# Attention's PV product in 64x64 tiles of TensorE: one PSUM bank for the values of both heads, one for the sums

### What does this kernel compute?

```python
# x: (32, 2048, 1024) float32; 16 heads of 64
def attn(x):                              # called with layernorm(x)
    qkv = einsum("bsd,ed->bse", x, W_qkv) # split in q, k, v of 16 heads
    q, k = rope(q), rope(k)
    scores = einsum("bhqd,bhkd->bhqk", q, k) / 8
    scores = where(tril, scores, -inf)
    out = einsum("bhqk,bhkd->bhqd", softmax(scores), v)
    return einsum("bsd,ed->bse", out, W_o)
x = x + attn(layernorm(x))
# feed-forward: one expert of 8 per sequence, picked from the mean over the
# sequence of z = layernorm(x)
h = relu(z @ W_down[idx] + b_down[idx])
x = x + (h @ W_up[idx] + b_up[idx]) * gate
```

### Which lines change?

V is stored without the ones, which become one 128x64 tile `ones_b`. A turn of PV is now four matmuls with 64x64 weights: for each head (column half) and each key half (row half), either V into the bank of values (4) or the ones into the bank of sums (5), the other one in the second turn. A group's end is one copy of bank 4 to `nrm` and one transposition of bank 5 straight from PSUM, then one reciprocal and one transposition of it. `PT` has ten buffers, four of them and the gathered expert weights (`wug`, `wdg`) in memory of their own, so that the waits on `s_sel` and those of the loads of x on PV go. The planner has other estimates and limits, models GpSimd, and charges `FENCE` where no burst stands ahead of a second turn.

```diff
--- before.py
+++ after.py
@@ -22,7 +22,7 @@
 NCORES = 8
 DC = D // 128
 NPAIR = NH // 2
-VW = 192 * NPAIR
+VW = 128 * NPAIR
 
 PERM64 = []
 for _blk in range(2):
@@ -33,10 +33,11 @@
 
 
 def plan_attention(steps, npair, nqb, npt):
-    SLOT, EXP0, LATE, MASK = 512, 240, 900, 3300
-    COPY, REST, QKEV, YEV = 3230, 7200, 6700, 3300
-    MAXP, PVMAX, RDY, HOLD, SPAN = 4, 3, 100, 2, 234
-    LAGMAX, FORCE, AHEAD = 5, 3, 0
+    SLOT, EXP0, LATE, FENCE = 512, 240, 900, 285
+    COPY, REST, TILE, HALF = 3300, 2600, 3350, 1650
+    MASK, ROPE, NORM = 970, 3030, 3000
+    MAXP, PVMAX, RDY, HOLD, SPAN = 6, 2, 100, 2, 236
+    LAGMAX, FORCE, AHEAD = 7, 2, 8
     ns = len(steps)
 
     def width(i):
@@ -59,8 +60,8 @@
     work = [0]
     for i in range(ns):
         work.append(work[-1] + EXP0 + 4 * width(i))
-    pe = act = dve = free = ready = 0
-    exp_end, usable, read = {}, {}, {}
+    pe = act = dve = pool = free = ready = 0
+    exp_end, usable, read, tile_end, rest_end = {}, {}, {}, {}, {}
     nxt = cur = pos = did = it = 0
     prev, rest = [], None
     firsts, proj, ends, border, rests = [], [], {}, {}, {}
@@ -75,8 +76,16 @@
                 begin = max(begin, read[it - npt] + LATE)
             act = begin + EXP0 + 4 * width(it)
             exp_end[it] = act
-            usable[it] = act + (MASK if diag(it) else 200)
+            usable[it] = act + 200
             until = act - width(min(it + 1, ns - 1)) - LATE
+        if 1 <= it <= ns and diag(it - 1):
+            pool = max(pool, exp_end[it - 1] + 300) + MASK
+            usable[it - 1] = pool + 200
+        for k in range(4):
+            if it - 2 - k in tile_end:
+                pool = max(pool, tile_end[it - 2 - k][k // 2] + 200) + ROPE
+        if it - 3 in rest_end:
+            pool = max(pool, rest_end[it - 3] + 200) + NORM
         burst = ended = None
         near = (HOLD and nxt < ns and not any(last(x) for x in prev)
                 and any(last(x) for x in range(nxt, min(nxt + HOLD, ns))))
@@ -103,6 +112,8 @@
                     cur += 1
                     pos = 0
         done = None
+        if prev and not burst:
+            pe += FENCE
         for k in prev:
             pe += width(k)
             read[k] = pe
@@ -113,13 +124,17 @@
             if rest is not None:
                 dve += REST
                 rests[it].append((rest[0], True))
+                rest_end[it] = dve
             dve = max(dve, done[1] + LATE) + COPY
             free = dve + 300
             border[it] = done[0]
             rest = (done[0], it)
         if ended:
-            dve = max(dve, ended[1] + LATE) + (QKEV if ended[0] == "P" else YEV)
+            step = TILE if ended[0] == "P" else HALF
+            dve = max(dve, ended[1] + LATE) + 2 * step
             ready = dve + 300
+            if ended[0] == "P":
+                tile_end[it] = (dve - step, dve)
         elif rest is not None and rest[1] < it:
             left = 99
             if cur < len(items):
@@ -160,7 +176,7 @@
     NG = NPAIR * NQB
     TPP = 2 * NQB
     NTIL = NPAIR * TPP
-    NPT = 8
+    NPT = 10
     assert NT == 16 and NQB == 4
     ITEMS, FIRSTS, PROJ, ENDS, BORDER, RESTS = plan_attention(STEPS, NPAIR, NQB, NPT)
     NIT = len(FIRSTS)
@@ -227,9 +243,10 @@
     aT = sb("aT", [128, DC * S], BF16)
     vsb_at = top[0]
     vsb = sb("vsb", [128, NT * VW], BF16)
+    spare = top[0]
+    top[0] += 16384
     ropeA = sb("ropeA_s", [128, S], F32)
     ropeB = sb("ropeB_s", [128, S], F32)
-    xa_at = top[0]
     xa = [sb(f"xa{i}", [128, D], F32) for i in range(2)]
     xr = [sb(f"xr{i}", [128, D], F32) for i in range(2)]
     u1b_at = top[0]
@@ -275,15 +292,15 @@
     wo = at("wob", [128, DC * D], BF16, Er)
     wdsel = at("wdsel", [128, DC * HE], BF16, Er + 8192)
     PT = [at(f"PT{i}", [128, 1024], BF16, Fr + 2048 * i) for i in range(6)]
-    PT += [at(f"PT{6 + i}", [128, 1024], BF16, xa_at + 2048 * i) for i in range(2)]
-    pvy = at("pvy", [128, 512], F32, xa_at + 4096)
+    PT += [at(f"PT{6 + i}", [128, 1024], BF16, spare + 2048 * i) for i in range(4)]
     nrm = [at(f"nrm{i}", [128, 512], F32, Fr + 12288 + 2048 * i) for i in range(2)]
     rb = [at(f"rb{i}", [128, 512], F32, Fr + 16384 + 2048 * i) for i in range(2)]
     xa += [at(f"xa{2 + i}", [128, D], F32, Fr + 4096 * i) for i in range(2)]
     t32 = [at(f"t32_{i}", [128, D], F32, Fr + 8192 + 4096 * i) for i in range(2)]
     acc = at("acc", [128, D], F32, Fr + 16384)
-    wug = at("wug", [65, D + 4], F32, Fr + 8192)
-    wdg = at("wdg", [128, DC * HE], F32, Fr + 8192 + 4608)
+    wug = at("wug", [65, D + 4], F32, spare + 8192)
+    wdg = at("wdg", [128, DC * HE], F32, spare + 8192 + 4608)
+    ones_b = at("ones_b", [128, 64], BF16, spare + 8192 + 4608 + 2048)
     assert Fr + 20480 <= nc.sbuf_usable_end, (Fr + 20480, nc.sbuf_usable_end)
 
     ps = nc.alloc_psum_tensor("ps", [128, 4096], F32)
@@ -312,8 +329,8 @@
     s_bn, s_st1, s_ln1, s_rs1, s_u1, s_tr, s_u1T, s_vmm, s_vev = (
         sem(n) for n in ("bn_a", "stats1", "ln1", "rstd1", "u1", "tr", "u1T", "vmm", "vev"))
     s_qk, s_qkev, s_rmul, s_rope = (sem(n) for n in ("qk_mm", "qk_ev", "rope_mul", "rope"))
-    s_s, s_exp, s_msk, s_pvf, s_pv, s_pvev, s_sum, s_rc, s_rb, s_norm, s_half = (
-        sem(n) for n in ("s_mm", "exp", "mask", "pv_first", "pv_second", "pv_ev", "l_sum", "l_rcp",
+    s_s, s_exp, s_msk, s_pvf, s_pv, s_pvev, s_rc, s_rb, s_norm, s_half = (
+        sem(n) for n in ("s_mm", "exp", "mask", "pv_first", "pv_second", "pv_ev", "l_rcp",
                          "l_rb", "norm", "proj_half"))
     s_womm, s_x1, s_bn2, s_st2, s_ln2, s_rs2, s_t, s_zb, s_acc, s_ztr, s_zT = (
         sem(n) for n in ("wo_mm", "x1", "bn_b", "stats2", "ln2", "rstd2", "t32", "zb", "acc",
@@ -413,37 +430,35 @@
                                start=True, stop=True)
             ins.then_inc(s_s, 1)
 
+        def pv_rows(i, I, turn):
+            p, qb, j = STEPS[i]
+            sg = max(0, j - 4 * qb) * 128
+            for h in range(2):
+                for k in range(2):
+                    r = slice(64 * k, 64 * k + 64)
+                    total = k ^ FLIP[i] ^ turn
+                    v = j * VW + p * 128 + 64 * h
+                    ins = e.matmul(bank(4 + total)[64 * h:64 * h + 64, sg:512],
+                                   ones_b[r, :] if total else vsb[r, v:v + 64],
+                                   PT[I % NPT][r, 512 * h + sg:512 * h + 512],
+                                   start=(j == 0 and turn == 0), stop=(last(i) and turn == 1),
+                                   skip_group_check=True)
+            return ins
+
         def pv_first(s, i):
-            p, qb, j = STEPS[i]
+            j = STEPS[i][2]
             I = s * NS + i
-            sg = max(0, j - 4 * qb) * 128
             e.wait_ge(s_exp, I + 1)
             if diag(i):
                 e.wait_ge(s_msk, s * NDIAG + DIAG_AT[i] + 1)
             if j == 0 and I > 0:
                 e.wait_ge(s_pvev, 2 * group(s, i))
-            for k in range(2):
-                h = k ^ FLIP[i]
-                r = slice(64 * k, 64 * k + 64)
-                e.matmul(bank(4 + h)[:, sg:512],
-                         vsb[r, j * VW + p * 192 + 64 * h:j * VW + p * 192 + 64 * h + 128],
-                         PT[I % NPT][r, 512 * h + sg:512 * h + 512],
-                         start=(j == 0), stop=False,
-                         skip_group_check=True).then_inc(s_pvf, 1)
+            pv_rows(i, I, 0).then_inc(s_pvf, 1)
 
         def pv_second(s, i, ready):
-            p, qb, j = STEPS[i]
             I = s * NS + i
-            sg = max(0, j - 4 * qb) * 128
-            e.wait_ge(s_pvf, 2 * (s * NS + ready + 1))
-            for k in range(2):
-                h = k ^ FLIP[i] ^ 1
-                r = slice(64 * k, 64 * k + 64)
-                e.matmul(bank(4 + h)[:, sg:512],
-                         vsb[r, j * VW + p * 192 + 64 * h:j * VW + p * 192 + 64 * h + 128],
-                         PT[I % NPT][r, 512 * h + sg:512 * h + 512],
-                         start=False, stop=last(i),
-                         skip_group_check=True).then_inc(s_pv, 1)
+            e.wait_ge(s_pvf, s * NS + ready + 1)
+            pv_rows(i, I, 1).then_inc(s_pv, 1)
 
         def banks_free(s, n):
             e.wait_ge(s_qkev, s * NTIL + TPP + 2 * NPROJ[n])
@@ -654,10 +669,7 @@
         def vev(n):
             t = n % NT
             e.wait_ge(s_vmm, n + 1)
-            dst = (vsb[:, t * VW:(t + 1) * VW].rearrange("p (g b c) -> p g b c", b=3, c=64)
-                   [:, :, 0:3:2, :])
-            src = bank(2 * (n % 2), 2).rearrange("p (g b c) -> p g b c", b=2, c=64)
-            e.copy(dst, src).then_inc(s_vev, 1)
+            e.copy(vsb[:, t * VW:(t + 1) * VW], bank(2 * (n % 2), 2)).then_inc(s_vev, 1)
 
         def rstd2(n):
             e.wait_ge(s_st2, n + 1)
@@ -724,11 +736,9 @@
                 sg = max(0, j - 4 * qb) * 128
                 e.wait_ge(s_s, I + 1)
                 if I >= NPT:
```

(28 more changed lines are left out.)

### What did one profiled run look like?

The page is one execution under the profiler, slowest core; times in us unless marked ns, Lnnn a source line. Parts: engine busy times, 40 slices in busy tenths (PEclk is TensorE's granted clock), DMA queues, the critical chain, the costliest instruction groups (busy, mean ns, idle before and its releaser), DMA issues.

```text
span 2243.7 us, 50358 instructions; the slowest of 8 cores (2217.7 to 2243.7 us)
## 1 busy us (share of the span) xinstructions
PE 1985.4 (88%) x15144; PEld 995.0 (44%) x15144; DVE 1417.3 (63%) x2640; ACT 1359.2 (61%) x1755; POOL 1201.9 (54%) x1300
## 2 busy tenths in 40 slices
PE   3989999988988999999897999998989799999895
PEld 1434444444434444444443444443444344444342
DVE  4546666569546666767845657664874557666584
ACT  1267777765327777775424777777442577777561
POOL 0166676635146767664406676764421676766361
PEclk9999999999999999999999999998999999999995
DMA  8101000086501122149620222116841122121704
GB/s 190 57 11 20 11 11 11 16 211 202 146 10 48 55 61 58 58 98 268 186 80 15 63 54 71 49 58 166 253 136 57 29 57 68 49 67 39 226 1 159
DMA packets 52650, 192.16 MB, mean 86 GB/s; under 512 B 6446, under 2 KB 6574, under 8 KB 52146
## 3 DMA queue, kind: packets, MB, share of 16 engines
q1 hardware_dynamic: 42482, 153.27, 19.7%
q0 software_dynamic: 9920, 35.68, 9.7%
HBM read 163.75 MB, written 58.72 MB: 99 GB/s over the span
## 4 chain that ended last, share of the span: by engine, by line
PE 58%; DVE 12%; issue 10%; POOL 8%; ACT 7%; DMA 3%; DVEq 0%; SPq 0%; ACTq 0%; POOLq 0%
PE ps L472 18%; PE ps L410 9%; PE ps L382 8%; PE ps L442 8%; PE ps L428 8%; ACT PT L734 7%; POOL qks L1017 4%; DVE xu L819 3%; POOL PT L1033 2%; DVE st6b L825 2%; DVE st6b L826 2%; PE ps L510 2%; DVE t L839 1%; PE ps L360 1%; PE ps L562 1%
## 5 line engine op out<-in xcount | busy, mean ns | idle before, releaser
L734 ACT ACTIVATE PT<-ps 128x1024 bf16<-128x1024 f32 (+3 forms) x1280 | 1096.7, 895 | 435.5 <-PE ps L410 325.9
L428 PE MATMUL ps<-PT,vsb 64*128 64x512 bf16 (+3 forms) x2560 | 426.0, 349 | 88.4 <-POOL PT L1033 48.0
L472 PE MATMUL ps<-uT,wqkb 64*128 64x512 bf16 x3584 | 481.2, 382 | 18.8 <-DVE t1b L786 17.1
L1017 POOL TENSOR_TENSOR qks<-qks,ropeB_s 128x512 f32<-128x512 f32 x256 | 328.8, 1285 | 176.5 <-DVE t1b L786 176.5
L442 PE MATMUL ps<-PT,vsb 64*128 64x512 bf16 (+3 forms) x2560 | 404.1, 349 | 7.0 <-PE ps L428 2.6
L1039 POOL TENSOR_TENSOR aT<-nrm,rb 128x512 bf16<-128x512 f32 x128 | 162.9, 1272 | 290.3 <-DVE rb L810 289.1
L1033 POOL TENSOR_SCALAR_AFFINE_SELECT PT<-PT 128x256 bf16<-128x256 bf16 x512 | 204.9, 408 | 176.8 <-ACT PT L734 176.0
L472 PEld LDWEIGHTS ps<-uT,wqkb 64*128 64x128 bf16 x3584 | 192.9, 95 | 193.4 <-issue 66.8
L410 PE MATMUL ps<-qk1q,qk1k 64*128 64x512 bf16 (+3 forms) x1280 | 235.7, 352 | 20.9 <-ACT PT L734 16.7
L796 DVE COPY nrm<-ps 128x512 f32<-128x512 f32 x128 | 87.7, 685 | 255.9 <-PE ps L442 255.9
L428 PEld LDWEIGHTS ps<-PT,vsb 64*128 64x128 bf16 x2560 | 156.8, 93 | 199.5 <-issue 127.0
(11 more groups left out here) (104 smaller groups left out, 2169.4 us busy)
## 6 DMA issues: line engine op xcount, KB each, us to landing
xa<-x SPq DMA_DIRECT2D x64, 512.0 KB, 4.8
xu<-x SPq DMA_DIRECT2D x50, 512.0 KB, 14.8
xr<-x_d SPq DMA_DIRECT2D x48, 512.0 KB, 3.5
out<-xr SPq DMA_DIRECT2D x48, 512.0 KB, 2.7
x_d<-xu SPq DMA_DIRECT2D x42, 512.0 KB, 7.1
wqkb<-wqk POOLq DMA_DIRECT2D x32, 512.0 KB, 5.6
wvb<-wv POOLq DMA_DIRECT2D x16, 512.0 KB, 17.5
wob<-wo POOLq DMA_DIRECT2D x16, 512.0 KB, 16.0
```

The costliest lines, as they stand in the source:

```text
L428: e.matmul(bank(4 + h)[:, sg:512], vsb[r, j * VW + p * 192 + 64 * h:j * VW + p * 192 + 64 * h + 128], PT[I % NPT][r, 512 * h + sg:512 * h ...
L472: ins = e.matmul(bank(6 + w), wqk[P % 2][rr, (w * DC + c) * 128:(w * DC + c + 1) * 128], uT[rr, c * S + qb * 512:c * S + qb * 512 + 512], ...
L734: e.activation(dst, src, AF.Exp, bias=-CSHIFT, scale=0.125).then_inc(s_exp, 1)
L1017: e.tensor_mul(qks[m % 2][:, :], qks[m % 2][:, :], ropeB[:, qb * 512:qb * 512 + 512]).then_inc(s_rmul, 1)
```

### How long did it take before?

| | |
|---|---|
| median of 3 runs | 2246.25 us (2241.76 to 2333.38) |
| profiled execution: its own time, span of the slowest core | 2245.26 us, 2243.7 us |
| spans of the 8 cores | 2217.7 to 2243.7 us |
| TensorE matmuls | 1985.4 us busy (88%), 15144 |
| TensorE weight loads | 995.0 us (44%), 15144 |
| VectorE | 1417.3 us (63%), 2640 |
| ScalarE | 1359.2 us (61%), of it 1096.7 us in 1280 exponentials |
| GpSimd | 1201.9 us (54%), 1300 |
| first PV turn (L428), second (L442) | 426.0 us, 404.1 us busy, 2560 matmuls each |
| idle before the exponentials | 435.5 us, of it 325.9 us released by the scores (L410) |

### What happened to the run time?

Change in run time: +2.6%.

The changed kernel takes 2302.98 us (median; 2301.79 to 2434.03) beside 2245.58 us before: ratio 1.026, 95% interval 1.0236 to 1.0283. It is slower by 57 us. The forecast was 2205 us. The ratio leaves out the slow run of each kernel; in the changed one's (2434.03 us) one die was granted a clock of 0.89 to 0.90, the other 0.97.

A forecast was written before the change was run, and what follows sets the result against it. It took attention as bound by TensorE, almost level with ScalarE, so TensorE's idle time and added columns reach the end: 2246 - 42 - 9 - 10 + 20 = 2205 us, 8 times in 10 between 2135 and 2325 us.

The forecast's parts named there:

- The gain: In attention, waits and VectorE work given back: 42, 9 and 10 us, 61 us in all.
- 42 us of TensorE's waits for masks and bank copies: Half of about 84 us over four attention stages, from 11.8 us (mask) and 9.1 us (second bank copy) around one.
- 9 us for the wait on the routing's weights: First exponential's wait, 17.2 us in one stage, goes; counted as 3 us in each of three stages.
- 10 us for VectorE's shorter group end: VectorE loses some 250 us of work over 128 groups, nearly all off the path; 10 us counted.
- four 64x64 tiles run at once: Condition for PV to keep two passes of its columns per step, each with four weight loads and four matmuls.
- The step that failed: PV's narrow diagonal passes lengthen by 0.03 us net each through issue of eight instructions, some 20 us.
- 640 such passes: Forecast's count of PV's diagonal passes of 128 or 256 columns, each 0.03 us longer.
- The rival: Issue overruns 0.21 us or array stops before PV: 154 us over 2560 passes, 2339 us; slower by over 2%: 0.27.
- the likeliest case: The main sum for attention: only 20 us of cost, from narrow PV passes, giving 2205 us.

### Why was the prediction wrong?

The forecast was 2205 us, 41 us less than before, and 2302.98 us were measured, 57 us more.

- **The gain came out near its size, not part by part.** The forecast gave back 61 us: 42 us of TensorE's waits for masks and bank copies, 9 us for the wait on the routing's weights and 10 us for VectorE's shorter group end. With PV alone put back to 64x128 tiles (both heads' V as weights, so that the sums are not computed) and the plan, the ten buffers, the copy and the transposition kept, the kernel took 2183.84 us beside 2248.8 us before: 65 us. How they divide among the parts was not run. The traces show that the 42 us were partly luck. TensorE's wait for the mask, 48.0 us over the kernel before, is gone altogether. Its wait for the bank copies did not fall: it was 23.7 us before, not the 36 us that four times one stage gives, and is 29.1 us in the changed kernel and 32.6 us with PV back in 64x128 tiles.

- **That four 64x64 tiles run at once held.** The four matmuls of a pass start within 0.01 us of each other, and the next pass of 512 columns comes 0.24 us later right after a change of shape and 0.21 us later otherwise.

- **The step that failed is the cost.** The forecast put 20 us on it, for narrow passes that would take longer to issue. The measured cost of the 64x64 form is 119 us (2302.98 less 2183.84), and it is in the main not issue. The forecast took 0.14 us between two narrow passes in the trace before as the time of four instructions; but that was a step from the scores to PV's second turn, where the median of 628 such places is 129 ns above the columns, a wait for the first turn's end. With all of attention in 64x64 tiles, which adds 6336 matmuls, a 128-column pass of eight instructions can be followed by the next after 0.06 us, passes of 256 and 128 columns behind a burst start 109 ns apart for 107 ns of columns, and the kernel took 2212.11 us, 91 us less than the changed one. So the lengthening that the 20 us stood for is not there; nor are 640 such passes, as 128 groups, two widths and two turns make 512.

- **The main cause of the outcome: TensorE stops at each change between 64x128 and 64x64, and this kernel has 2252 such changes in attention, where the one before had none between its scores, bursts and PV.** A burst is a run of projection or up-product matmuls put into an iteration. Scores, projections and the up product kept 64x128 weights, PV got 64x64. At a change the next matmul starts 96 to 107 ns (median) later than the columns need, against 2 to 3 ns where the shape stays and nothing is waited for, and the weight loads begin only with it (2 to 4 ns ahead, against 214 ns from a burst to PV in the kernel before). The Trainium skill says the same in "TensorEngine Tiling (Array Packing)", Key Properties: a change of tiling mode drains TensorE; the length of the stop is this trace's. Splitting PV's matmuls in the old kernel, with its own plan, cost 97 us (2345.56 us), so the cause needs no other part of the change. With all of attention in one shape, 91 of the 119 us went. The clock is no rival: the slowest core was granted 0.963 before, 0.968 in the changed kernel and 0.966 with 64x128 tiles.

- **Why 2252 stops of 0.1 us cost 119 us and not 225.** A stop costs little where TensorE stood in a wait already, and that depends on the place. With 1260 changes of shape, all in iterations without a burst of projection, the kernel took 32 us more than without any; with 992, all in iterations with a burst, 89 us more: 26 and 90 ns each. The traces with PV in 64x128 tiles and of the changed kernel show two such waits. From the scores to PV (663 places) TensorE lost 83.8 us without any change of shape and 94.9 us with one, 17 ns more a place: with 64x128 tiles 495 of these starts wait for the end of PV's own first turn (they come 135 ns after its semaphore), and the stop runs at the same time. Nearly all of these places (632) are in iterations without a burst, half of the 1260. From PV to the scores, in iterations without a burst (628 places), 67.2 us became 89.2 us, 35 ns more a place; there 368 places already waited over 50 ns, 152 of them until 0.24 us after an exponential. In contrast, from a burst to PV (465 places) 1.3 us became 47.8 us, the full 100 ns a place, and from PV to the scores in iterations with a burst (496) 29.2 us became 63.3 us, 69 ns a place.

That ScalarE has little to gain from an earlier score in iterations without a burst also shows in its own timeline, in the changed kernel across several changes of shape:

```profile
803.82 4.77 ACT L744 ACTIVATE PT<-ps 128x1024 bf16<-128x1024 f32 x5 [0.28 <-PE ps L427]
```

Five exponentials in 4.77 us without a gap, while TensorE stops twice in each step. With a burst TensorE is the one that is waited for: with the changes only there, the exponentials' wait for the scores rose from 369.5 to 454.8 us, and with the changes only elsewhere to 377.0 us. For the same reason the scores in 64x64 tiles as well, which halves the number of changes but leaves two in each iteration with a burst, gained nothing (2308.74 us): from PV to the scores 69 us went, and from the scores to the bursts 46 us, from a burst to the scores 10 us and from the scores to PV 15 us came. I had expected 2180 to 2230 us there, with each stop at its full price.

- **The rival was named but given too small a chance.** The forecast held it possible that "the array stops between the scores' shape and PV's", at 0.06 us in each of 2560 passes and 154 us in all, for 2339 us. The stop is longer (0.1 us), its count is smaller (2252), and half of it is covered; the measured cost lies between the 20 us of the likeliest case and these 154 us.

What stays open: all of attention in 64x64 tiles is still 28 us above the 64x128 form of PV (2212.11 and 2183.84 us). The traces put 20 of them between the scores and PV (83.8 and 103.9 us), where the wait for the first turn's end has a median of 142 ns in place of 115. Loads of 64x64 weights take 104 ns where those of 64x128 take 93 ns, and the four tiles of a pass start 0.035 us apart there; whether either makes the 28 us was not tried. What ends the rest of TensorE's waits from PV to the scores was not told apart either.

### What carries over to other kernels?

Count the changes of tile shape in TensorE's stream before giving one product its own tile shape, and price each at about 0.1 us where TensorE would have waited for nothing (100 ns a place from a burst to PV), and at far less where it stands in a wait anyway, be it for another engine or for its own last pass (17 ns from the scores to PV). If a product gains from smaller tiles, bring its neighbours to the same shape: here 6336 more matmuls, in one shape, cost less than the 2252 changes. A short time between two matmuls in a trace is only an issue time if nothing is waited for there; check the same transition in many places. And a window is not the kernel: the wait for the bank copies fell in one of 400 us and rose in the whole trace.

### What did the runs show of the hardware?

- Four 64x64 tiles work at full rate together, two of them fed from the same 64 partitions with different columns and writing the two halves of one bank: starts within 0.01 us in the changed kernel (0.035 us with all of attention in 64x64 tiles), passes 0.21 to 0.24 us apart for 512 columns.
- A change between 64x128 and 64x64 costs 96 to 107 ns in either direction; after one, the second pass comes 27 ns late (median of PV passes in the changed kernel), and with no change in attention it comes 2 ns late. Its first weight load starts 2 to 4 ns before its matmul, where it starts 214 ns before it from a burst to PV without a change.
- Eight instructions (four loads, four matmuls) of 128 columns can go by in 0.06 us.
- A matmul that waits for TensorE's own earlier pass starts 135 ns after that pass's semaphore (495 of 663 places with PV in 64x128 tiles).
